# One-hot rows of dst made on POOL between the gathers of a two-layer graph network

**Profiler page.** How to read it: one execution, slowest core, us unless ns; L and a number is a source line. 1 busy time by engine, 2 the same in 40 slices (tenths; PEclk the granted TensorE clock), 3 DMA queues, 4 the chain that set the end, 5 groups by cost and what they waited for, 6 DMA issues and landing times.

```text
span 2604.2 us, 51024 instructions
## 1 busy us (share of the span) xinstructions
PE 2048.2 (79%) x14407; PEld 1657.4 (64%) x14407; DVE 1659.2 (64%) x4972; ACT 1042.9 (40%) x2340; POOL 1253.1 (48%) x1298
## 2 busy tenths in 40 slices
PE   4255647777999987888788878777735999999997
PEld 2134436665777765666556666666633888998887
DVE  7143556551465666676767777677775487887886
ACT  2132224444443444433334332333314455555553
POOL 1423324667554567565566552000032577777771
PEclk6555555555566667666666666667666799999999
DMA  8769552226554545443444442212112244444442
GB/s 201 171 146 230 149 152 80 97 96 183 159 159 139 156 123 146 128 115 110 114 129 132 114 127 68 68 51 68 34 33 69 73 122 116 121 124 122 123 121 50
DMA packets 349119, 307.36 MB, mean 118 GB/s; under 512 B 45622, under 2 KB 312710, under 8 KB 348846
## 3 DMA queue, kind: packets, MB, share of 16 engines
q1 hardware_dynamic: 299847, 192.76, 29.5%
q0 software_dynamic: 45696, 108.91, 14.0%
q10 hardware_dynamic: 3305, 2.44, 0.4%
HBM read 171.68 MB, written 132.32 MB: 117 GB/s over the span
## 4 chain that ended last, share of the span: by engine, by line
PE 48%; DVE 28%; issue 10%; DVEq 5%; ACT 5%; DMA 3%; SPq 1%; POOL 1%; ACTq 0%; POOLq 0%
PE bank L1150 11%; PE bank L1052 6%; PE bank L1121 4%; DVE arena L1853 4%; DVE zacc L1597 3%; PE bank L1091 3%; PE bank L1119 3%; PE bank L1034 3%; PE bank L1039 3%; DMA arena<-scr_rec 2%; PE bank L1285 2%; DVEq L1590 2%; PE bank L1315 2%; PE bank L1295 2%; DVE arena L1842 2%
## 5 line engine op out<-in xcount | busy, mean ns | idle before, releaser
L626 POOL DMA_INDIRECT scr_rec<-arena,posi x408 | 408.6, 1001 | 448.2 <-ACT arena L748 208.9
L629 POOL DMA_INDIRECT scr_rec<-arena,posi x408 | 392.0, 961 | 246.3 <-ACT arena L751 132.8
L1150 PE MATMUL bank<-arena 128*125 128x129 f32 x2048 | 485.8, 385 | 13.2 <-DVE zacc L1597 8.7
L667 POOL DMA_INDIRECT arena<-scr_PP,srcg x408 | 402.6, 987 | 184.0 <-issue 162.5
L1150 PEld LDWEIGHTS bank<-arena 128*125 128x125 f32 x2048 | 386.9, 268 | 43.1 <-issue 15.2
L1597 DVE SCALAR_TENSOR_TENSOR zacc<-zacc,arena,bank 125x129 f32 x512 | 178.1, 348 | 286.8 <-issue 118.9
L1578 DVE TENSOR_SCALAR arena<-cst,arena 128x125 f32<-128x125 f32 x1024 | 300.9, 355 | 11.7 <-DVE arena L1513 10.7
L1052 PE MATMUL bank<-wt,eat 17*128 17x128 f32 x816 | 183.2, 404 | 36.9 <-ACT arena L751 36.9
L1566 DVE TENSOR_REDUCE arena<-bank 125x2 f32<-125x512 f32 x256 | 176.0, 688 | 50.0 <-PE bank L1121 46.8
L758 ACT COPY arena<-bank 128x384 f32<-128x384 f32 x136 | 58.6, 484 | 372.6 <-PE bank L1052 372.6
L1052 PEld LDWEIGHTS bank<-wt,eat 17*128 17x128 f32 x816 | 165.4, 302 | 41.7 <-issue 40.7
(11 more groups left out here) (312 smaller groups left out, 4059.6 us busy)
## 6 DMA issues: line engine op xcount, KB each, us to landing
arena<-scr_rec SPq DMA_DIRECT2D x32, 1064.0 KB
arena<-scr_rec SPq DMA_DIRECT2D x32, 1056.0 KB
arena<-scr_rec SPq DMA_DIRECT2D x64, 512.0 KB
arena<-scr_rec SPq DMA_DIRECT2D x68, 360.0 KB
scr_rec<-fillrow SPq DMA_DIRECT2D x52, 261.0 KB, 6.4
scr_rec<-fillrow SPq DMA_DIRECT2D x2, 6786.0 KB, 41.5
scr_rec<-arena,posi POOLq DMA_INDIRECT x816
scr_rec<-fillrow SPq DMA_DIRECT2D x52, 132.0 KB, 2.3
```

The costliest lines, as they stand in the source:

```text
L626: pool.indirect_dma_start(rec[0], bass.IndirectOffsetOnAxis(ap=posi[:, t:t + 1], axis=0), recr[u % NR][:, k, :], None).then_inc(s_sc[u % N ...
L629: pool.indirect_dma_start(recw, bass.IndirectOffsetOnAxis(ap=posi[:, t:t + 1], axis=0), recr[u % NR][:, k, 0:RW], None).then_inc(s_sc[u % ...
L667: pool.indirect_dma_start(g1[g % GB][:, D * k:D * (k + 1)], None, scr["PP"][0:TN, :], bass.IndirectOffsetOnAxis(ap=srcg[:, t - HALF:t - HA ...
L1150: mm = pe.matmul(o, prob[:, k, :], rows[t % ROWS][:, k, 0:D + 1], start=(k % 2 == 0), stop=(k % 2 == 1))
```

**Starting point.**

| what | value |
|---|---|
| time, median of 3 runs | 2602.09 us (2599.4 to 2607.39) |
| profiled execution | 2606.05 us, span 2604.2 us |
| busy over the span | PE 79%, DVE 64%, ACT 40%, POOL 48% |
| first gather of the last stage | 2006.44 us |
| first operation of DVE behind the loop's steps (L1873) | 2580.91 us |
| granted TensorE clock, last eight of 40 slices | 0.9 or more of full speed |

**Reference program.**

```python
def _directional_msg(x, src, dst, edge_attr, req, W1, b1, W2, b2, n_nodes):
    x_j = x[src]
    m = jnp.concatenate([x_j, edge_attr, req_e], axis=-1)
    h = jax.nn.relu(m @ W1 + b1) @ W2 + b2
    return jax.ops.segment_sum(h, dst, num_segments=n_nodes)
h_in  = _directional_msg(x, src_f, dst_f, edge_attr[:E], req, W1f, ...)   # one half of the edges
h_out = _directional_msg(x, src_b, dst_b, edge_attr[E:], req, W1b, ...)   # the other half
x = x + jax.nn.relu(((1.0 + eps) * x + h_in + h_out) @ Wu + bu)
```

**Patch.** VectorE no longer makes the one-hot rows of the old half. POOL makes them a tile at a time (128x64 instead of the 128x256 of a chunk), one behind each gather, for the group whose gathers were issued just before; a last round has one-hot tiles and no gathers. There are four buffers of a chunk's rows instead of three, and POOL waits for TensorE's product of the chunk four before. The `distc` buffers move up behind the fourth. At the end of a pass POOL waits for VectorE's shift of `rel`, which it now reads.

```diff
+EO = 4
-        ohd1 = [sq_[:, CT * WIN * k:...].rearrange("p (k w) -> p k w", w=WIN) for k in range(EB)]
+        ohd1 = [sq_[:, CT * WIN * k:...].rearrange("p (k w) -> p k w", w=WIN) for k in range(EO)]
...
             with pool.Fori(0, passes) as kp:
-                for g in range(CD // 2):
-                    if g >= GB:
+                for g in range(CD // 2 + 1):
+                    if GB <= g < CD // 2:
                         pool.wait_ge(s["addh"], kp * CD + 2 * (g - GB + 1))
                         pool.sem_inc(s["spturn"], 1)
                     for k in range(BC):
-                        t = HALF + BC * g + k
-                        pool.indirect_dma_start(...).then_inc(s_g1[g % GB], 16)
-                pool.wait_ge(s["fld"], (kp + 1) * CD)
+                        if g < CD // 2:
+                            t = HALF + BC * g + k
+                            pool.indirect_dma_start(...).then_inc(s_g1[g % GB], 16)
+                        if g >= 1:
+                            d = 2 * (g - 1) + k // CT
+                            t = HALF + CT * d + k % CT
+                            if k % CT == 0 and d >= EO:
+                                pool.wait_ge(s["pso"], kp * CD + (d - EO + 1))
+                                pool.sem_inc(s["spturn"], 1)
+                            oh = pool.tensor_scalar(ohd1[d % EO][:, k % CT, :], iota[:, 0:WIN], rel[:, t:t + 1], None,
+                                                    ALU.is_equal)
+                            if k % CT == CT - 1:
+                                oh.then_inc(s["ohd"], 1)
+                pool.wait_ge(s["nextw"], (kp + 1) * 4)
                 pool.sem_inc(s["spturn"], 1)
...
 # TensorE
-                            mm = pe.matmul(bank[1][:, 0:WIN], pred[d % EB][:, P * k:P * (k + 1)], ohd1[d % EB][:, k, :],
+                            mm = pe.matmul(bank[1][:, 0:WIN], pred[d % EB][:, P * k:P * (k + 1)], ohd1[d % EO][:, k, :],
...
 # VectorE, dst_added(d)
                     if d >= EB:
                         dve.wait_ge(s["pso"], kp * CD + (d - EB + 1))
-                    dve.tensor_tensor(ohd1[d % EB], iota[:, 0:WIN]....to_broadcast([P, CT, WIN]),
-                                      rel[:, t0:t0 + CT]....to_broadcast([P, CT, WIN]),
-                                      ALU.is_equal).then_inc(s["ohd"], 1)
                     dve.wait_ge(s["ea"], kp * CD + (QU + d + 1))
```

More of the change, by code:

```diff
@@ L333, in build @@
         xagain = take(NB * D)[0:R, :]
-        ohd1 = [sq_[:, CT * WIN * k:CT * WIN * (k + 1)].rearrange("p (k w) -> p k w", w=WIN) for k in range(EB)]
-        distc = [sq_[:, CT * WIN * EB + CT * P // 2 * k:CT * WIN * EB + CT * P // 2 * (k + 1)].bitcast(BF16)[0:R, :]
+        ohd1 = [sq_[:, CT * WIN * k:CT * WIN * (k + 1)].rearrange("p (k w) -> p k w", w=WIN) for k in range(EO)]
+        distc = [sq_[:, CT * WIN * EO + CT * P // 2 * k:CT * WIN * EO + CT * P // 2 * (k + 1)].bitcast(BF16)[0:R, :]
                  for k in range(2)]
@@ L665, in _ @@
                     for k in range(BC):
-                        t = HALF + BC * g + k
-                        pool.indirect_dma_start(g1[g % GB][:, D * k:D * (k + 1)], None, scr["PP"][0:TN, :],
-                                                bass.IndirectOffsetOnAxis(ap=srcg[:, t - HALF:t - HALF + 1], axis=0)
-                                                ).then_inc(s_g1[g % GB], 16)
-                pool.wait_ge(s["fld"], (kp + 1) * CD)
+                        if g < CD // 2:
+                            t = HALF + BC * g + k
+                            pool.indirect_dma_start(g1[g % GB][:, D * k:D * (k + 1)], None, scr["PP"][0:TN, :],
+                                                    bass.IndirectOffsetOnAxis(ap=srcg[:, t - HALF:t - HALF + 1], axis=0)
+                                                    ).then_inc(s_g1[g % GB], 16)
+                        if g >= 1:
[9 more added lines that the diff above has]
+                pool.wait_ge(s["nextw"], (kp + 1) * 4)
                 pool.sem_inc(s["spturn"], 1)
@@ L1803, in dst_added @@
                 def dst_added(d):
-                    t0 = HALF + CT * d
                     if d >= EB:
                         dve.wait_ge(s["pso"], kp * CD + (d - EB + 1))
-                    dve.tensor_tensor(ohd1[d % EB], iota[:, 0:WIN].rearrange("p (o w) -> p o w", o=1).to_broadcast([P, CT, WIN]),
-                                      rel[:, t0:t0 + CT].rearrange("p (k o) -> p k o", o=1).to_broadcast([P, CT, WIN]),
-                                      ALU.is_equal).then_inc(s["ohd"], 1)
                     dve.wait_ge(s["ea"], kp * CD + (QU + d + 1))
```

**Effect.** Slower: a run takes 6.3% more time than it did.

The changed kernel takes 2767.24 us (median of 10 runs, 2754.39 to 2773.02); the kernel before took 2600.52 us on the same chips (10 runs, 2589.23 to 2609.53). The ratio is 1.063, with a 95% interval of 1.061 to 1.066: slower by 6.3%, 167 us. The forecast was 2648 us, slower, with a range to 2690.

A forecast was written before the change was run, and what follows sets the result against it. POOL was taken to become the last stage's limit: 528 us of gathers and gaps plus 93 us of one-hots make 621 us, ending the loop 51 us later; slightly softened, the forecast was 2648 us, range 2580 to 2690 us.

The forecast's parts named there:

- VectorE sets the pace, TensorE is next, POOL has little room: Last stage: VectorE's one-hot tiles begin 4.40 us apart, TensorE idles 0.20 us a step, POOL needs 528 of 574 us.
- the 0.20 us forecast: TensorE's idle time in a last-stage step with an old-half chunk, the most such a step could gain.
- A tile costs POOL about 0.23 us: Last stage on POOL: a 64-column one-hot takes about 230 ns, estimated from one-input operations of 390 and 130 elements.
- The gathers and their gaps stay as they are: Last stage on POOL: 402.6 us of gathers and about 125 us of issue gaps remain, with the one-hots on top.
- The prediction's other side: POOL's one-hot fits the 0.30 us before each gather; 20 us saved, 2582 us; chance of faster by over 0.3%: 0.31.
- break even: Last stage on POOL: neither gain nor loss at about 0.1 us added for each tile.
- From POOL's work to the time: Last stage: POOL needs 621 us and ends at 2627; the loop ends at 2632 instead of 2581, 51 us later.
- its 93 us: Last stage on POOL: the estimated total of 408 one-hot operations of about 230 ns.
- the 5 us: End of the last stage: time after POOL ends for the last chunk to be multiplied and added.
- At most 20 us are to be had from VectorE's side: Last stage: relieving VectorE gains at most TensorE's idle 0.20 us in each of 102 steps, about 20 us.

**Why the prediction had the right direction and mechanism and under a third of the size.**

The main cause: POOL was at its limit before the change, and 408 one-hot tiles put in series with its 408 gathers made it the engine that everything waits for, with 0.47 us for each tile where 0.23 were forecast. Its own work in the last stage rose from 527.7 to 717.2 us, and the stage from 574.5 to 740.8 us. When POOL made the tiles into a buffer that nobody reads, and VectorE made the rows it always made, the kernel was just as slow (2761.25 us, ratio 1.068); with the one-hot work left out on VectorE, and on POOL for all but the first four chunks, it took 2583.51 us. The forecast was 2648 us from 2602, a loss of 46 us; the loss was 167 us (2767.24 against 2600.52).

- *VectorE sets the pace, TensorE is next, POOL has little room.* The order of the engines held, but POOL had less room than the forecast gave it. With the one-hot work gone from VectorE and all but gone from POOL a common step fell from 4.40 to 4.22 us, so VectorE had held it up, by nearly the 0.20 us forecast. POOL needed 527.7 of 574.5 us, but the other 46.8 us lay at the two ends: 21.4 us were waits for VectorE, 21.1 of them before 2172 us, and 25.4 us came after its last gather. From 2172.32 us to its last gather at 2554.56 the kernel before issued 295 gathers 1.30 us apart with no gap over 0.31 us. Afterwards POOL waited only 8.5 us for VectorE and 2.2 us for TensorE, and of the chain of waits from 2100 to 2500 us its two operations and the gaps between them hold 98%.

- *A tile costs POOL about 0.23 us.* This is the term that was mis-sized, and the step that failed. The estimate came from casts of 390 and 130 columns, and the tile is a comparison with a scalar of each partition. It took 0.47 us, 0.503 us on average: 204.9 us for 408 where 93 were forecast. With a plain copy of the same 64 columns in its place the operation took 0.24 to 0.25 us and the kernel 2628.64 us, so the line was drawn rightly but for another instruction: 0.23 us is the price of a copy. With 8 columns the comparison still took 0.32 us (2683.08 us); with a constant for the scalar 0.40 us (2724.69 us); with add for the comparison nothing changed (2765.31 us). Most of the cost is fixed, 0.30 us by the two widths, and belongs to this kind of instruction; what POOL does in that time these runs do not show. The Trainium skill, GPSIMD Engine Reference, section When to use GPSIMD, calls one-input operations there roughly line-rate. For this short comparison the runs disagree, and they decide: 56 more columns added 0.15 us to a fixed 0.30, or 2.7 ns a column, where VectorE's own comparison of 256 columns took 0.43 us in all, under 1.7 ns a column.

- *The gathers and their gaps stay as they are.* The sum nearly held (527.7 us before, 512.3 after), the parts did not. The gap before a gather shrank from 0.30 to 0.17 us, and another of 0.03 us came before each tile; the gathers grew from 402.6 to 430.6 us. Thus 204.9 + 28.0 (gathers) + 13.7 (new gaps) - 57.1 (old gaps) = 189.5 us more work, as 717.2 - 527.7 says. The prediction's other side, that the gap before a gather takes the whole tile in, was true for 0.13 us a tile and no more, and longer gathers gave back 0.07 of it; break even was put at 0.1 us added for each tile, and 0.46 us were added (189.5 / 408).

- *From POOL's work to the time.* The stage had 46.8 us that POOL did not use before, and 23.6 us after: 189.5 - 23.2 = 166.3 us, the measured difference of the stage. The forecast handled this step rightly in kind: it took the unused time off its 93 us, left 5 us for the last chunk, and came to 51. It left out POOL's waits, 10.7 us after the change, and the 5 us were 12.9: another 18.6 us of the miss. The tile, 204.9 us where 93 were forecast, alone took the forecast out of its range, since all of the excess lands in the time once POOL is the limit.

- *At most 20 us are to be had from VectorE's side.* The bound held, but the other side of the forecast, a gain of 20 us with 2582 us, was not to be had. With the one-hot work gone from VectorE and all but the first four chunks' tiles gone from POOL, the kernel took 2583.51 us against 2590.68 us, ratio 0.998 (0.995 to 1.001). The steps did get shorter (4.22 us for 4.40), but five of them, 19.9 us, need 16 gathers, and these took POOL 21.1 us at 1.32 us each. POOL waited for nothing from 2048 us to its last gather, VectorE waited for gathered rows seven times between 2100 and 2500 us (12.0 us; never there before), and single steps took up to 7.7 us. So even a tile that cost POOL nothing would have brought little or nothing, as long as the gathers keep their pace. No run made the gathers faster, so what TensorE alone would then allow is not shown.

- *TensorE's lower clock is a follower.* The granted clock in mid-stage fell from 1.00 to 0.78 as TensorE waited between its matmuls, and one group of eight matmuls on the edge attributes (L1297) took 2.07 us where it takes 1.15 at full clock. It makes the waits of the other engines look longer, but POOL does not wait for them: its 10.7 us of such waits bound what the clock could add through POOL.

**What to carry to other kernels.**

Before moving work to an engine "with time to spare", add up its own work in the stage, gaps included, and compare it with the stage: 48% over the whole span was 92% in this stage, and all of the time in its middle. Look there for a stretch in which the engine waits for nothing: such an engine has no room there, though the chain of waits names others. Price the very instruction on that engine, with its kind and its operands; a copy of the same shape was half of it, and for short rows most of the cost is the instruction and not the columns. Ask also what is to be gained if the move were free: here it was nothing clear of the noise (ratio 0.998).

**What the runs showed of the hardware that was not expected.**

A POOL instruction that begins while VectorE runs its one-hot of the other half (0.75 us, two inputs in SBUF) ends only after it. Timeline of the changed kernel:

```profile
2388.06 0.75 DVE L1844 TENSOR_TENSOR arena<-iotaw,dsts 128x576 f32<-128x576 f32 x1
2388.14 0.99 POOL L678 TENSOR_SCALAR sq_<-cst,rel 128x64 f32<-128x64 f32 x1
...
2302.64 0.75 DVE L1844 TENSOR_TENSOR arena<-iotaw,dsts 128x576 f32<-128x576 f32 x1
...
2302.83 1.45 POOL L669 DMA_INDIRECT arena<-scr_PP,srcg  x1 [0.16 <-issue]
...
2384.50 0.69 DVE L1850 TENSOR_TENSOR arena<-bank,arena 128x512 f32<-128x512 f32 x1
2384.78 0.46 POOL L678 TENSOR_SCALAR sq_<-cst,rel 128x64 f32<-128x64 f32 x1
```

The tile took 0.99 us instead of 0.47, the gather 1.45 instead of 1.02. It is regular: of 50 tiles that begin within that operation 48 end 0.31 to 0.33 us after it, and of 45 gathers 42 end 0.88 to 0.91 us after it (the other three began within its first 0.01 us and were not held). VectorE's adds with one input in PSUM hold nothing up: the 18 tiles that begin within L1850 and the 98 within L1861, between 2100 and 2700 us, all took 0.46 to 0.48 us. The kernel before had such gathers too (1.48 us at 2297.29, behind L1836 at 2297.20), which is why the means lie over the usual value. The Trainium skill, GPSIMD Engine Reference, section Specifications, says that the engine shares its SBUF interfaces with VectorE and contends with VectorE's instructions that have two SBUF inputs; by that rule, these rows agree.

A tile also makes the next gather longer (1.01 to 1.03 us behind a comparison, 0.97 behind a copy, 0.94 with nothing between), while it shortens the gap ahead of it from 0.30 to about 0.16 us. The Trainium skill, Perfetto Trace Analysis, section GPSIMD Engine Instruction, advises timing such instructions from start to start, not by the duration shown; the pitch of 1.25 us before, 1.37 us with the copy and 1.68 us with the comparison is that measure, and the stage's length follows it.
